# Layer norms and router through the value product's bank, experts and router in other groups, in a one-core transformer layer

**Profile.** How to read it: one execution, slowest core, us unless ns; L and a number is a source line. 1 busy time by engine, 2 the same in 40 slices (tenths; PEclk the granted TensorE clock), 3 DMA queues, 4 the chain that set the end, 5 groups by cost and what they waited for, 6 DMA issues and landing times.

```text
span 1845.5 us, 31511 instructions
## 1 busy us (share of the span) xinstructions
PE 1666.2 (90%) x9888; PEld 1386.2 (75%) x9888; DVE 1324.1 (72%) x3504; ACT 1072.2 (58%) x3978; POOL 893.0 (48%) x1221
## 2 busy tenths in 40 slices
PE   3888998999989998999989999899998999989987
PEld 2667776777877777777777778777786877878875
DVE  3777776687767777776777777677777677767765
ACT  2675775556745566455765466555675556756550
POOL 2565554544644555444554445463554544644430
PEclk9899998999989999899999999999999999989998
DMA  2323330221112121122111121021210222111101
GB/s 81 110 98 115 115 115 26 80 92 58 49 47 79 69 81 47 58 70 76 51 47 59 69 102 45 27 81 69 81 47 23 82 72 78 47 47 69 65 17 57
DMA packets 23666, 124.48 MB, mean 67 GB/s; under 512 B 3009, under 2 KB 7505, under 8 KB 10705
## 3 DMA queue, kind: packets, MB, share of 16 engines
q1 hardware_dynamic: 21968, 118.02, 18.1%
q0 software_dynamic: 1536, 4.46, 0.9%
HBM read 105.69 MB, written 16.78 MB: 66 GB/s over the span
## 4 chain that ended last, share of the span: by engine, by line
PE 55%; DVE 20%; POOL 9%; ACT 8%; issue 6%; DMA 0%; POOLq 0%; DVEq 0%; ACTq 0%
PE pj L843 7%; PE pj L845 6%; PE pj L844 6%; PE tp L923 5%; PE tp L903 4%; POOL ropeA L345 3%; PE ov L845 3%; PE ov L844 3%; PE ov L843 3%; DVE ropeA L606 3%; DVE ropeB L608 3%; ACT sq_junk L431 3%; PE op L843 3%; POOL rms L336 2%; PE op L845 2%
## 5 line engine op out<-in xcount | busy, mean ns | idle before, releaser
L328 POOL TENSOR_TENSOR ropeA<-ropeA,ropeB 128x384 f32<-128x384 f32 x256 | 258.3, 1009 | 410.8 <-DVE ropeB L608 410.8
L463 ACT ACTIVATE pT<-tp 128x128 fp32r<-128x128 f32 (+3 forms) x512 | 227.4, 445 | 293.4 <-PE tp L923 291.0
L450 ACT ACTIVATE prob<-sc,nbias 128x128 f32<-128x128 f32 (+3 forms) x512 | 271.2, 531 | 189.9 <-DVE nbias L630 186.6
L641 DVE TENSOR_TENSOR pT<-tp,pT 128x128 fp32r<-128x128 f32 (+3 forms) x512 | 248.7, 486 | 179.5 <-ACT pT L463 175.9
L352 POOL TENSOR_SCALAR prob<-prob,rsum 128x128 f32<-128x128 f32 (+3 forms) x384 | 189.5, 497 | 340.5 <-DVE rsum L635 336.5
L630 DVE TENSOR_REDUCE nbias<-sc 128x1 f32<-128x128 f32 (+3 forms) x512 | 238.5, 479 | 73.3 <-PE sc L913 71.1
L923 PE MATMUL tp<-ident_f,prob 128*128 128x128 f32 x1280 | 236.6, 286 | 38.2 <-DVE qkT L621 29.1
L843 PE MATMUL pj<-W,ln1T 128*128 128x512 f32 x512 | 228.9, 447 | 34.3 <-DVE ropeB L608 29.0
L345 POOL TENSOR_TENSOR ropeA<-ropeA,rinv 128x384 f32<-128x384 f32 x256 | 208.1, 834 | 103.0 <-DVE rinv L615 102.8
L923 PEld LDWEIGHTS tp<-ident_f,prob 128*128 128x128 f32 x1280 | 156.1, 144 | 96.9 <-issue 43.0
L431 ACT ACTIVATE sq_junk<-pj 128x128 f32<-128x128 f32 x768 | 201.5, 276 | 38.2 <-PE pj L845 34.7
(11 more groups left out here) (101 smaller groups left out, 4204.7 us busy)
## 6 DMA issues: line engine op xcount, KB each, us to landing
W<-w_split SPq DMA_DIRECT2D x56, 1024.0 KB, 4.8
WE<-w_split SPq DMA_DIRECT2D x32, 1024.0 KB, 4.8
w_split<-W SPq DMA_DIRECT2D x8, 1024.0 KB, 6.7
staging<-in_w_slices SPq DMA_DIRECT2D x12, 512.0 KB, 4.4
w_split<-WE SPq DMA_DIRECT2D x4, 1024.0 KB, 5.6
out_h<-h SPq DMA_DIRECT2D x8, 512.0 KB, 2.9
staging<-in_wo SPq DMA_DIRECT2D x4, 512.0 KB, 4.4
emb<-in_table,idx_all POOLq DMA_INDIRECT x32, 2.9
```

The lines of the kernel that those rows point to most:

```text
L328: nc.gpsimd.tensor_tensor(ropeA[:, t], ropeA[:, t], ropeB[:, t], ALU.add)\
L450: nc.scalar.activation(prob[:, u % 4, 0:w], sc[u % 2][:, 0:w], ACT.Exp, bias=nbias[:, u:u + 1], accum_out=rowsum[:, u:u + 1]).then_inc(s_e ...
L463: nc.scalar.activation(pT[:, u // NT, 0, 0:t + 1, t * P:(t + 1) * P], tp[u % 2][:, 0:t + 1, :], copy).then_inc(s_pTh, 1)
L641: nc.vector.tensor_tensor(pT[:, r, 1, 0:t + 1, cols], tp[u % 2][:, 0:t + 1, :], raw(pT[:, r, 0, 0:t + 1, cols]), ALU.subtract)\
```

**Old kernel.**

| | before |
|---|---|
| median of 3 runs | 1848.71 us (1848.25 to 1851.92) |
| profiled execution: its own time / span | 1847.66 us / 1845.5 us |
| PE busy | 1666.2 us, 90% of the span |
| DVE busy | 1324.1 us, 72% |
| ACT busy | 1072.2 us, 58% |
| POOL busy | 893.0 us, 48% |
| mean granted TensorE clock | 0.959 |

**Computes.**

```python
h = emb_weight[x] + (lora_A.T[x] @ lora_B.T) * 2.0          # (8, 512, 256)
a = layernorm(h)
q, k, v = heads(a @ wq), heads(a @ wk), heads(a @ wv)       # 16, 8, 8 heads of 128
q, k = rope(rms_norm(q, q_norm_w)), rope(rms_norm(k, k_norm_w))
attn = softmax(q @ k.T / sqrt(128) + causal_mask)           # each k, v head serves 2 q heads
h = h + (attn @ v) @ wo
n = layernorm(h)
w, sel = top_k(n @ gate_w.T, 2); w = softmax(w)             # 8 experts, two per token
h = h + sum_e w_full[:, e] * (n @ expert_w[e].T)            # dense over all experts
```

**Patch.**

- The LoRA products and the transposes of both layer norms go through `ov` instead of `tp`, in two halves one after the other. Both norms' statistics, root and scaling run in halves (two row tiles each). The norms are turned in the group after the one that scales them.
- The router's product moves from the end of group 1 to step 1 of group 3, its eight steps on VectorE are spread over groups 3 and 4, the experts move to groups 4 to 7, and the gather of embedding rows to group 2, one tile a step.
- For the last batch, the preceding batch's fourth chunk of experts (four products) stands behind the last group; chunks 0 and 1 of the last batch are loaded ahead into `W`; its experts use four PSUM banks; the last store is cut in two.
- In the opening the rotation tables are made before the embedding, and the second staging load waits for the gather. `staging` now shares its place with `ln2T`, `ln1T` has two buffers, and the pieces of the weights are split in another order of groups.

```diff
 LN2_G = 1
-ROUTE_G = 2
-EXPERT_G = 2
+FETCH_G = 2
+ROUTE_G = 3
 LORA_G = 3
 LN1_G = 4
-TURN_G = 6
-PIECES = [0, 1, ("wo", 0), 2, 3, ("wo", 1), 4, 8, 5, ("wo", 2), 6, 9, 7, ("wo", 3), 10, 11]
-PIECE_G = [-1, -1, -1, 0, 1, 1, 2, 2, 3, 3, 4, 4, 5, 5, 6, 7]
+EXPERT_G = 4
+ROUTE_AT = [(ROUTE_G, 2), (ROUTE_G, 3), (ROUTE_G, 4), (ROUTE_G, 6), (ROUTE_G, 7),
+            (ROUTE_G + 1, 0), (ROUTE_G + 1, 1), (ROUTE_G + 1, 2)]
+PIECES = [0, 1, ("wo", 0), 2, 3, 4, ("wo", 1), 5, 6, ("wo", 2), 7, ("wo", 3), 8, 9, 10, 11]
+PIECE_N = [-1, -1, -1, 0, 1, 2, 2, 3, 4, 4, 5, 6, 6, 7, 8, 9]
+def pieces_of(n):
+    return [i for i, k in enumerate(PIECE_N) if k == n]
...
+def chunk_of(n):
+    b, g = divmod(n, NKV)
+    if b <= 0 or g < EXPERT_G:
+        return None
+    if b < B - 1:
+        return g - EXPERT_G
+    return {EXPERT_G: 0, EXPERT_G + 1: 1, NKV - 1: 2}.get(g)
...
-        staging = sb("staging", [P, 2, SL])
         W = sb("W", [P, 2, 2, KC, 512], F32R)
         WE = sb("WE", [P, 2, 2, KC, 512], F32R)
         wo_s = sb("wo_s", [P, 2, NH, D], F32R)
         gate_f = sb("gate_f", [P, KC * NE])
         gate_s = sb("gate_s", [P, 2, KC * NE], F32R)
         xn = sb("xn", [P, NT, D])
-        lnT = [sb(f"ln{i}T", [P, 2, KC, T], F32R) for i in (1, 2)]
+        ln1T = sb("ln1T", [P, 2, 2, KC, T], F32R)
+        with nc.sbuf_tensor("staging", [P, 2, SL], F32) as staging:
+            pass
+        ln2T = sb("ln2T", [P, 2, KC, T], F32R)
...
+        def norm_of(n):
+            b, g = divmod(n, NKV)
+            if g == LN2_G and b > 0:
+                return layer2(b - 1), h[:, (b - 1) % 2], ln2T
+            if g == LN1_G and b + 1 < B:
+                return layer1(b + 1), emb[:, :, 0:D], ln1T[:, (b + 1) % 2]
+            return None
+        late_banks = [pj[0][:], pj[1][:], sc[0][:], sc[1][:]]
+        def expert_bank(b, f):
+            return pj[f % 2][:] if b < B - 1 else late_banks[f % 4]
...
-                sp.dma_start(W[:, n % 2].rearrange("p a k n -> p (a k n)").bitcast(F32), w_split[n % NKV])\
+                src = w_split[n % NKV] if n < GROUPS else w_split[NKV + n - GROUPS]
+                sp.dma_start(W[:, n % 2].rearrange("p a k n -> p (a k n)").bitcast(F32), src)\
                     .then_inc(s_wload[n % 2], 16)
...
+                c = x % NCH if x < NCH * (B - 1) else 2 + x % NCH
+                sp.dma_start(WE[:, x % 2].rearrange("p a k n -> p (a k n)").bitcast(F32), w_split[NKV + c])\
+                    .then_inc(s_eload[x % 2], 16)
...
+            for dst, src in ((ident_f[:], ident), (loraB[:], lora_b), (norm_in[:], norm_w), (cs[:], rope)):
+                sp.dma_start(dst, src).then_inc(s_const, 16)
             stage(0)
-            for dst, src in ((ident_f[:], ident), (loraB[:], lora_b), (norm_in[:], norm_w), (cs[:], rope),
-                             (iota_e[:], iota), (gate_f[:], gate), (mask_f[:], mask)):
+            for dst, src in ((iota_e[:], iota), (gate_f[:], gate), (mask_f[:], mask)):
                 sp.dma_start(dst, src).then_inc(s_const, 16)
+            sp.wait_ge(s_gather, 16 * NT)
             stage(1)
-            stage(2)
-            for i in range(len(PIECES)):
-                store_parts(i)
-                if i + 3 < len(PIECES):
-                    stage(i + 3)
-                if PIECES[i] == ("wo", 3):
-                    load_slice(NKV)
-                if PIECES[i] == NKV + 2:
-                    load_slice(NKV + 1)
-            load_chunk(0)
-            load_chunk(1)
-            for n in range(NKV - 1, GROUPS):
+            for n in range(-1, GROUPS):
                 b, g = divmod(n, NKV)
-                if n + 3 < GROUPS and n + 3 >= NKV + 2:
+                for i in pieces_of(n):
+                    sp.wait_ge(s_split_lo, i + 1)
+                    if i + 2 < len(PIECES):
+                        stage(i + 2)
+                    store_parts(i)
+                if NKV <= n + 3 < GROUPS + 2:
                     load_slice(n + 3)
-                c = g - EXPERT_G
-                if b > 0 and 0 <= c < NCH:
-                    x = NCH * (b - 1) + c + 2
-                    if x < NCH * B:
-                        load_chunk(x)
...
-                    store(b - 1)
-            for x in (NCH * B - 2, NCH * B - 1):
-                load_chunk(x)
-            store(B - 1)
-            sp.wait_ge(s_stored, 16 * B)
+                if n == PIECE_N[-1]:
+                    load_chunk(0)
+                    load_chunk(1)
+                c = chunk_of(n)
+                if c is not None:
+                    load_chunk(NCH * (b - 1) + c + 2)
+                    if c == NCH - 1:
+                        store(b - 1)
+            load_chunk(NCH * (B - 1) + 1)
+            store(B - 2)
+            for pair in range(2):
+                sp.wait_ge(s_ffc, 2 * NCH * NT * B - 4 * (1 - pair))
+                sp.dma_start(out[B - 1, 2 * pair * P:2 * (pair + 1) * P].rearrange("(t p) d -> p t d", p=P),
+                             h_of(B - 1, 2 * pair, 2 * pair + 2)).then_inc(s_stored, 16)
+            sp.wait_ge(s_stored, 16 * (B + 1))
...
+            def norm_root(e, pair):
+                rows = slice(2 * pair, 2 * pair + 2)
+                pool.wait_ge(s_aggr, NT * e + 2 * (pair + 1))
+                nc.gpsimd.tensor_scalar(std[:, rows], mv[:, rows, 1], LN_EPS, 1.0, ALU.add, ALU.mult)\
                     .then_inc(s_var, 1)
-                pool.wait_ge(s_var, e + 1)
-                nc.gpsimd.tensor_tensor(std[:], std[:], half[:, 0:NT], ALU.pow).then_inc(s_std, 1)
+                pool.wait_ge(s_var, 2 * e + pair + 1)
+                nc.gpsimd.tensor_tensor(std[:, rows], std[:, rows], half[:, 0:2], ALU.pow).then_inc(s_std, 1)
...
+                    if u < NT and g == FETCH_G and b + 1 < B:
+                        fetch(b + 1, u)
...
+            def lora_copy(b):
+                act.wait_ge(s_loraT, b + 1)
+                nc.scalar.activation(loraT[:], ov[0:R, :], copy).then_inc(s_loraC, 1)
+            def normed_hi(e, dst, pair):
                 act.wait_ge(s_xt, 2 * e + pair + 1)
                 cols = slice(2 * pair * P, 2 * (pair + 1) * P)
-                nc.scalar.activation(lnT[which][:, 0, :, cols],
-                                     tp[pair][:].rearrange("p (k t) n -> p k (t n)", k=KC),
-                                     copy).then_inc(s_xh, 1)
+                nc.scalar.activation(dst[:, 0, :, cols], ov[:].rearrange("p (k n) -> p k n", k=KC), copy)\
+                    .then_inc(s_xh, 1)
...
-                pieces = [i for i, k in enumerate(PIECE_G) if b == 0 and k == g]
+                pieces = pieces_of(n)
+                turned = norm_of(n - 1)
                 for u in range(U):
-                    if u == 2 and b + 1 < B and g == LORA_G:
-                        lora_copy(b + 1, 0)
-                        lora_copy(b + 1, 1)
+                    if u == 1 and b + 1 < B and g == LORA_G:
+                        lora_copy(b + 1)
+                    if u in (2, 4) and turned:
+                        normed_hi(turned[0], turned[2], u // 2 - 1)
                     if u < NT and nxt:
                         squares(n + 1, u)
-                    if u == 4 and b + 1 < B and g == TURN_G:
-                        normed_hi(layer1(b + 1), 0, 0)
-                        normed_hi(layer1(b + 1), 0, 1)
                     if u == 6:
                         normalise(n, 7)
-                    if u == 6 and b > 0 and g == LN2_G:
-                        normed_hi(layer2(b - 1), 1, 0)
-                        normed_hi(layer2(b - 1), 1, 1)
                     if u == 6 and nxt:
                         queries_hi(n + 1, 0)
                         queries_hi(n + 1, 1)
-                    if u == 2 and b > 0 and g == ROUTE_G:
+                    if u == 5 and b > 0 and g == ROUTE_G:
                         expert_odds(b - 1)
-                    if u in (1, 5) and pieces:
-                        split(pieces.pop(0))
+                    if u == 5 and pieces:
+                        split(pieces[0])
                     probs_hi(n, u)
                     if u == 5:
                         normalise(n, 6)
+                    if u == 7 and len(pieces) > 1:
+                        split(pieces[1])
...
             def embed(b, pair):
                 dve.wait_ge(s_loraM, 2 * b + pair + 1)
                 rows = emb[:, 2 * pair:2 * pair + 2, 0:D]
-                nc.vector.scalar_tensor_tensor(rows, tp[pair][:].rearrange("p (t k) n -> p t (k n)", t=2),
+                nc.vector.scalar_tensor_tensor(rows, ov[:].rearrange("p (t n) -> p t n", t=2),
                                                LORA_SCALING, rows, ALU.mult, ALU.add).then_inc(s_emb, 1)
-            def norm_stats(e, rows):
-                for t in range(NT):
+            def norm_stats(e, rows, pair):
+                for t in (2 * pair, 2 * pair + 1):
                     nc.vector.bn_stats(stats[:, t], rows[:, t]).then_inc(s_stat, 1)
```

(191 more changed lines are left out.)

82 lines of the change are left out of this document (26 added, 56 removed).

**After the run.** Run time went down by 4.1%.

The changed kernel takes 1770.93 us (median of four, 1769.22 to 1784.65) against 1850.32 us before: ratio 0.9586, 95% interval 0.9535 to 0.9637, that is 67 to 86 us less where 50 us were forecast. The profiled execution took 1769.23 us, its span is 1767.4 us (1845.5 before) and its mean granted clock 0.987 (0.959 before).

What follows compares the result with a forecast made beforehand. TensorE was taken to bound the kernel where the change acts. Savings of 40 (loop) + 5.5 + 2.4 (end) + 1.5 (four banks, split store) + 1 (opening) = 50 us gave about 1798 us, range 1778 to 1830.

Steps and rivals of the forecast that it cites:

- the norm's transpose comes a group later and finds its rows ready: Second layer norm in the loop: rows computed one group before their transpose; seven of nine waits, 32 of 41.7 us, go.
- taking norm and LoRA tiles off the two transpose banks: Loop: transposes and LoRA products leave the banks the probabilities use, removing their waits for DVE, 7.6 and 3.7 us.
- a net 40 us in the loop: Loop: 43 us of waits, plus 10 us for thinner-spread router steps and the clock, less 13 us, leaving 40 us.
- take 13 us back for the bank in series and the evictions inserted: Loop: norm halves in series in a single bank, evictions inserted in DVE's order; a quarter of the gain lost, 13 us.
- the end gives some 9 us: End: four products moved into PE's gap 5.5 us, first twelve matmuls faster 2.4, four banks 1, split store 0.5 us.
- the opening gives 1 us: Opening: tables no longer before the rotation, removing a 2.68 us wait; the serial bank costs as much; 1 us counted.
- The way to be slower: Inserted evictions delay DVE's maximum and probabilities, three groups per batch, 3 us each, seven batches: 1856 us; chance of slower 0.07.

**Why the prediction missed: the stall was VectorE's, and the clock paid as much again.**

**The main cause.** Most of what the change gained had been lost in VectorE's queue, which it works off in order. At both layer norms VectorE stood idle for GpSimd's root of the variance (40.4 us over the run, up to 4.1 us at once), which was last in its step of GpSimd's queue though its input had long been ready; at the router it stood idle for ScalarE's exponential (12.7 us, up to 1.9 us). Everything TensorE needed from VectorE was queued behind. With only the root moved forward the old kernel went from 1850 to 1819 us; with the exponential moved too, to 1803 us, 47 of the 79 us that the whole change brought. With only the roots moved back, the new kernel rose from 1771 to 1808 us; as it is, VectorE waits 0.3 us in all for them. The change moves both items along with cutting the norms in halves and spreading the router's steps. The root counts in both kernels. The exponential does not: with the router packed again, the new kernel had VectorE's wait for it back (13.0 us) and took 1784 us, 13 us more in the median, but by an estimate only 1 to 5 us more at like clocks and with the same idle time of TensorE. The 32 us that the two items do not explain in the old kernel are not traced to one cause: 16.6 us of them are busy time in six batches, and some 9 us lie in the opening.

The Trainium skill, Trainium Architecture — The Big Picture, section "Inside one NeuronCore", says that each engine runs its own instruction stream and meets the others only through semaphores. The trace agrees: one late 1.01 us operation on GpSimd held VectorE 4.04 us and, through it, TensorE 4.5 us.

**Step: the norm's transpose comes a group later and finds its rows ready, so its 32 us of waiting go. Wrong in cause, near in size by luck.** With the second norm turned a group later and scaled where it was, the old kernel took 1849 us, ratio 0.9989 (0.9977 to 1.0002), although the router's exponential had been moved forward in it as well. The stall of 4.6 us moved to the next transpose. The profile names as releaser the instruction that came last; what that instruction itself had waited for was one step further up and was not looked at. The waits went all the same, because the same change also moved the root.

**Step: taking norm and LoRA tiles off the two transpose banks removes 11 us of waits. Wrong as put.** The new kernel has new waits on the value product's bank (10.5 us for the LoRA transposes). The bank's worth is another: with the same new places and the old transpose banks the kernel took 1817 us, 46 us more, since norm and probability tiles then waited for each other's eviction. This 46 us and the root's 37 us are each measured with everything else in place; they can't be added.

**Step: a net 40 us in the loop, 10 us of it for the router's steps and the clock together. The term that was mis-sized.** Over six batches TensorE's idle time fell by 26.1 us and its busy time, for the same matmuls, by 29.2 us. The idle part is near the forecast, 30 us net of norm and bank for seven batches, but by chance, since neither the norm nor the bank acted as forecast. The wait for rotated tiles, the router's share of the term, fell from 29.0 to 10.5 us. The busy part is the clock, 0.959 to 0.987 in the mean. In the old kernel most of the long stalls were followed within a few us by a stretch at the lower of the two levels, 1.2 instead of 2.4 GHz: the stall of 4.5 us by 6.8 us in all six batches, the one of 2.5 us by 3.4 us in the five batches that had it, the one of 2.0 us by 3.4 us in four of six. A fourth stretch of 3.4 us stood in every batch behind the LoRA products, after a wait of only some 0.5 us. These windows of that kernel lie in the stall and behind it (us; busy us of PE, PEld, DVE, ACT, POOL; granted clock; DMA share, GB/s):

```profile
1177.50:1182.30 4.80, 0.26 (x3) 0.11 (x2) 1.08 (x4) 0.89 (x2) 3.39 (x5) 1.00 0.00 0
1182.30:1189.10 6.80, 6.10 (x28) 5.36 (x29) 3.47 (x9) 2.78 (x5) 1.61 (x2) 0.51 0.00 0
```

The 50 us forecast for the whole fell short mostly by this term. What the two moved instructions do not explain of the loop, 16.6 us of busy time in six batches, is clock too. With the root and the exponential moved alone, every batch still had a low stretch of 6.8 us at the second norm's eight transposes and one of 3.4 us behind the LoRA products; the new schedule, which puts the two halves of each into different steps, has neither. The bank is not what removed them: with everything new but the old transpose banks the clock was 0.985 too.

The Trainium skill, TensorE: Matmul & The Clock Gate, section "A second HAM failure mode: psum-queue depth-cycling", tells of a kernel in which TensorE "micro-idles between MM groups" and its clock swings between the two levels. The traces agree in part. Most low stretches followed stalls, but neither the length of a stall nor the total idle time decided. Two stalls of 2.0 us were followed by none, a wait of 0.5 us in every batch by one of 3.4 us, and with the transposes in the old banks TensorE idled 98.7 us in six batches, more than the 95.2 us of the old kernel, in waits of 1.5 us and less, at a clock of 0.985. And in the new kernel a low stretch comes in some batches behind the router's product with its 8 columns, while TensorE is busy without a gap (windows of the new kernel, same columns; the first holds that product):

```profile
1168.00:1174.50 6.50, 6.50 (x43) 5.51 (x43) 1.80 (x6) 2.43 (x11) 1.56 (x2) 1.00 0.01 3
1174.50:1178.00 3.50, 3.50 (x14) 2.87 (x12) 2.66 (x7) 1.90 (x10) 1.84 (x3) 0.51 0.00 0
```

In this batch TensorE had waited 1.5 us for the LoRA transposes' bank shortly before, up to 1166.9 us. In the last batch there is neither that wait nor LoRA work: TensorE is busy for the whole 9 us from 1585 to 1594 us, the product among it, and from 1594.4 to 1598.0 us the granted clock is 0.53 all the same.

**Step: take 13 us back for the bank in series and the evictions inserted. Not tested.** The net idle gain came out near 43 less 13 us, but since the 43 us were wrong in cause, this fit does not confirm the 13; no run isolated it.

**Step: the end gives some 9 us. Wrong.** From the last attention addition to the end it took 43.3 us before and 43.4 us after. The forecast let four expert products of the last-but-one batch move into an idle gap of TensorE for 5.5 us. With these products put back into the last group the new kernel took 1770.45 us at a clock of 0.987, against 1769.2 us: 1 us. Eight additions of the moved products went into VectorE's queue around the last norm, and TensorE still ran the first twelve expert matmuls of the last batch at 0.43 us each instead of the 0.23 us forecast. The Trainium skill, TensorE: Matmul & The Clock Gate, section "Wait — 56ns, not 53.3ns?", gives 426.7 ns at 1.2 GHz and 215.7 ns at 2.4 GHz for 512 columns; the trace agrees with the first, and at the upper level shows 0.23 us, a little more than the page's figure.

**Step: the opening gives 1 us. Wrong: 9.0 us.** The first attention result is added at 83.9 instead of 93.0 us. The place of the rotation tables, for which 2.68 us had been counted and then set off against the serial bank, gives 1.2 us of it (85.1 us when only the tables are made behind the first norm again). The gather of embedding rows took 6.90 us before and 2.82 us where the second load of raw weights waits for it, so the rows land 4.1 us sooner. If all of this reaches TensorE, 3.7 us are left; they, among the halves of the norm and the rotation taken in pairs, were not isolated.

**The way to be slower,** evictions inserted in VectorE's order that delay it, did not come: idle time fell in the loop as a whole, although the group with LoRA and router has new short stalls. Its price does not follow from its terms either: three groups of 3 us in seven batches are 63 us, while the 1856 us named lie some 7 us above the old time.

**What stays open:** whether it is the parting of the halves of norm and LoRA products that keeps the clock up beyond the two moved instructions, since no run undid it alone, and why the new kernel's own executions differ by 15 us: at a clock of 0.978 it took 1784.65 us, at 0.987 1769.2 us. Only one execution at 0.987 was traced. Two near copies of the new kernel were traced at 0.978, one with the tables and one with the four products put back. They have low stretches of 3.4 to 6.8 us behind the router's product in each of the six batches, and 12.7 and 15.8 us more busy time in them; this shows where such time goes, not why some executions have it.

**What to carry to other kernels.**

Follow a wait up the chain until an engine is found that is busy with something else: the first releaser named may only be the first to meet a stalled in-order queue. A tiny cross-engine operation (here a root of 1 us) belongs at the front of its engine's step, not at the end. When a stall is priced on a kernel that TensorE bounds, look at the granted clock behind it: here the matmuls gave back as much as the waits. When transposes are put between others, give them a bank in which nothing else is waiting.

**What the runs showed of the hardware that was not expected.**

- After stalls of 2.0 to 4.5 us TensorE mostly ran 3.4 to 6.8 us at half clock (after 2.0 us in four batches of six). Short waits did not always spare it: 1.3 and 1.0 us around the norm's eight transposes were followed by 6.8 us, and 0.5 us between the LoRA products by 3.4 us. With the halves of norm and LoRA work in different steps, waits of 1.5 us and less, as much idle time in sum as in the old kernel, left the mean clock at 0.985.
- A product of 24 matmuls with 8 columns was followed by a stretch at half clock without any gap in TensorE's work for 9 us before it (the last batch of the new kernel), in some batches of one execution and not in others. Traces of near copies of the kernel at 0.978 have such a stretch in every batch; executions of one kernel differ by 15 us at these two clocks.
- The gather of embedding rows took 6.90 us with two loads of 512 KB issued beside it and 2.82 us when the second waited for it; the small constants were issued in another order too, so the cause is not isolated.
- On VectorE the same four scalings of the norm's rows took 1.38 us in the kernel before and 2.53 us with the root early, when GpSimd was working too; the two windows cannot tell whether that is the cause.
